# First-phase scores in fp32 on 32x64 parts of the array, and the inverse on all four quarters, in a fused attention kernel

**Profiler page.** How to read it: one execution, slowest core, us unless ns; L and a number is a source line. 1 busy time by engine, 2 the same in 40 slices (tenths; PEclk the granted TensorE clock), 3 DMA queues, 4 the chain that set the end, 5 groups by cost and what they waited for, 6 DMA issues and landing times.

```text
span 2883.8 us, 68093 instructions
## 1 busy us (share of the span) xinstructions
PE 2766.8 (96%) x25872; PEld 2362.1 (82%) x25872; DVE 2067.5 (72%) x3857; ACT 1545.6 (54%) x2677; POOL 1161.1 (40%) x1626
## 2 busy tenths in 40 slices
PE   6999989999999999999999999999999999899997
PEld 5898778987789777898788887888878997689885
DVE  7658956689556885568855788557985579855786
ACT  4545654456544564545654456544665446654455
POOL 5006840068400783007820178201781027800277
PEclk9999999999999999999999999999999999999998
DMA  5012210122101221022210122102220022200011
GB/s 203 2 38 71 88 58 2 38 89 74 53 2 52 76 80 47 2 68 64 77 46 2 67 67 80 41 2 72 71 97 15 2 75 74 96 9 29 32 52 52
DMA packets 84397, 155.69 MB, mean 54 GB/s; under 512 B 8256, under 2 KB 41024, under 8 KB 79680
## 3 DMA queue, kind: packets, MB, share of 16 engines
q1 hardware_dynamic: 81936, 150.76, 15.7%
q10 hardware_dynamic: 2096, 0.14, 0.1%
HBM read 112.33 MB, written 38.54 MB: 52 GB/s over the span
## 4 chain that ended last, share of the span: by engine, by line
PE 60%; POOL 23%; issue 10%; DVE 4%; ACT 2%; POOLq 1%; DMA 0%; DVEq 0%; ACTq 0%
PE WORK L513 8%; PE WORK L514 8%; PE WORK L515 8%; PE EB L662 7%; PE EB L637 5%; POOL PR L480 4%; PE WORK L626 4%; POOL ZB L488 4%; POOL XR L476 3%; POOL RSTD L461 3%; POOL ZB L489 3%; PE SBANK L617 2%; PE SBANK L618 2%; PE SBANK L513 2%; PE WORK L662 2%
## 5 line engine op out<-in xcount | busy, mean ns | idle before, releaser
L480 POOL TENSOR_TENSOR PR<-PR,SM 128x1024 f32<-128x1024 f32 x128 | 243.4, 1905 | 1437.5 <-DVE SM L1118 1436.4
L513 PE MATMUL SBANK<-XH,WQH 128*128 128x256 f32 x1024 | 294.4, 287 | 0.0
L513 PE MATMUL WORK<-WSH,XH 128*128 128x256 f32 x1024 | 292.4, 286 | 0.1
L515 PE MATMUL SBANK<-XH,WQL 128*128 128x256 f32 x1024 | 289.6, 283 | 0.0
L515 PE MATMUL WORK<-WSH,XL 128*128 128x256 f32 x1024 | 289.6, 283 | 0.0
L514 PE MATMUL WORK<-WSL,XH 128*128 128x256 f32 x1024 | 289.5, 283 | 0.0
L514 PE MATMUL SBANK<-XL,WQH 128*128 128x256 f32 x1024 | 289.4, 283 | 0.0
L875 ACT CAST ETB<-WORK 128x512 fp32r<-128x512 f32 x256 | 148.7, 588 | 243.5 <-PE WORK L626 171.2
L797 ACT ACTIVATE KT<-WORK,BIAS 64x512 fp32r<-64x512 f32 x256 | 174.9, 683 | 183.0 <-PE WORK L515 179.6
L990 DVE SCALAR_TENSOR_TENSOR KT<-WORK,BIAS,KT 64x512 fp32r<-64x512 f32 x256 | 192.0, 750 | 106.4 <-ACT KT L797 102.7
L1076 DVE TENSOR_TENSOR ETB<-WORK,ETB 128x512 fp32r<-128x512 f32 x256 | 174.4, 689 | 107.8 <-ACT ETB L875 106.2
(11 more groups left out here) (162 smaller groups left out, 7650.7 us busy)
## 6 DMA issues: line engine op xcount, KB each, us to landing
XRAW<-in_turned_dram SPq DMA_DIRECT2D x64, 512.0 KB, 4.4
XR<-_attn_hidden_states_dram SPq DMA_DIRECT2D x128, 256.0 KB, 2.7
out_dram<-ZB SPq DMA_DIRECT2D x128, 256.0 KB, 2.1
WSH<-wo_split SPq DMA_DIRECT2D x8, 1024.0 KB, 4.9
WSL<-wo_split SPq DMA_DIRECT2D x8, 1024.0 KB, 8.0
WSH<-wv_split SPq DMA_DIRECT2D x7, 1024.0 KB, 5.0
WSL<-wv_split SPq DMA_DIRECT2D x7, 1024.0 KB, 7.1
QRHS<-q_kept SPq DMA_DIRECT2D x8, 512.0 KB, 5.3
```

The lines of the kernel that those rows point to most:

```text
L480: nc.gpsimd.tensor_tensor(pr, pr, SM[:, s, :].rearrange("p (h a) -> p h a", a=1).to_broadcast([P, HEADS, LM]), ALU.mult).then_inc(b_norm, 1)
L513: nc.tensor.matmul(out_ap, lh, rh, start=start, stop=False)
L515: return nc.tensor.matmul(out_ap, ll, rh, start=False, stop=stop)
```

**Timings so far.**

| what | value |
|---|---|
| time, median of 3 runs | 2886.28 us (2884.66 to 2887.98) |
| the profiled execution: time, span | 2885.72 us, 2883.8 us |
| TensorE (PE) busy | 2766.8 us, 96% |
| VectorE (DVE) busy | 2067.5 us, 72% |
| ScalarE (ACT) busy | 1545.6 us, 54% |
| GpSimd (POOL) busy | 1161.1 us, 40% |
| chain that ended last | PE 60%, POOL 23%, issue 10%, DVE 4%, ACT 2% |

**Computes.**

```python
q, k, v = heads(x @ Wqkv + bqkv);  q = q / sqrt(32)
q_l, k_l = means of q, k over 32 tokens each            # 64 landmarks
attn1 = softmax(q @ k_l.T)      # 2048 x 64
attn2 = softmax(q_l @ k_l.T)    # 64 x 64
attn3 = softmax(q_l @ k.T)      # 64 x 2048: the "scores" of the first phase
V = attn2                       # inverse, 6 rounds
for _ in range(6):
    KV = attn2 @ V
    V = 0.25 * V @ (13*I - KV @ (15*I - KV @ (7*I - KV)))
out = attn1 @ (V @ (attn3 @ v)) @ Wout + bout
x = layernorm(x + out)
x = layernorm(x + int8_matmul(quantised x, quantised rhs))
```

**Patch.** Scores: the keys KT are kept once, in fp32, where they were kept as an fp32r value and its rest; ScalarE writes the even head of a pair and VectorE the odd one. A pair's scores are eight fp32 matmuls on 32x64 parts of the array, in place of eight fp32r matmuls on all of it. Inverse: each step puts half of its results into the PIB bank and half into a bank of the ring, from all four 64x64 quarters of the array. The keys of group 1 are computed ahead, as those of group 0 were. All four step tables are new.

```diff
 def ahead(step):
-    return step[0] == "XT" or step[:2] == ("K", 0)
+    return step[0] == "XT" or step[0] == "K" and step[1] < 2
 RING = [s for s in PE_STEPS if s[0] in ("K", "V", "ET", "YT", "AT", "TU") or s[0] == "TR" and s[2] == 0
-        or s[0] == "PINV" and PINV[s[1]] == "A"]
+        or s[0] == "PINV" and s[1]]
...
+            def small(dst, at, left, right, p):
+                for h in range(2):
+                    r, to = slice(64 * h, 64 * h + 64), 64 * h if dst is PIB else 64 - 64 * h
+                    mm = nc.tensor.matmul(dst[to:to + 64, at * LM:(at + 1) * LM], left[r, p, :],
+                                          EYE[r, :] if right is None else right[r, p, :], start=True, stop=True)
+                return mm
...
                     elif kind == "S":
-                        _, p, c = st
-                        pe.wait_ge(k_lo, b * (G * CH) + g * CH + c + 1)
+                        p = st[1]
+                        g, q = p // 2, p % 2
+                        pe.wait_ge(k_act, b * (G * CH) + g * CH + CH)
+                        pe.wait_ge(k_dve, b * (G * CH) + g * CH + CH)
                         if p:
-                            pe.wait_ge(s_exp, b * (PAIRS * CH) + (p - 1) * CH + c + 1)
+                            pe.wait_ge(s_exp, b * (PAIRS * CH) + p * CH)
...
-                        nc.tensor.matmul(SBANK[:, toks], QLH[:, g, cols], KT[:, p % 2, toks], start=True, stop=False)
-                        nc.tensor.matmul(SBANK[:, toks], QLL[:, g, cols], KT[:, p % 2, toks], start=False, stop=True
-                                         ).then_inc(s_ready, 1)
+                        for x in range(2):
+                            for i in range(4):
+                                r = slice(32 * i, 32 * i + 32)
+                                mm = nc.tensor.matmul(SBANK[64 * x:64 * x + 64, i * 512:(i + 1) * 512], QD[r, g, q, :],
+                                                      KT[r, g % 2, q, x * 512:(x + 1) * 512], start=True, stop=True)
+                        mm.then_inc(s_ready, 1)
...
                     elif kind == "PINV":
-                        for left, right, dst in {"KT": [(KN, None, PIB)], "A": [(KN, VTI, PIB), (VTI, KN, w)],
-                                                 "C": [(ATI, T1, PIB)], "E": [(ATI, T2, PIB)],
-                                                 "V": [(T1, VTI, PIB)]}[what]:
...
+                        if what == "KT":
+                            for p in range(PAIRS):
+                                mm = small(PIB, p, KN, None, p)
+                        elif what == "A":
+                            for p in range(PAIRS):
+                                small(PIB, p, KN, VTI, p)
+                                mm = small(w, p, VTI, KN, p)
+                        else:
+                            left, right = {"C": (ATI, T1), "E": (ATI, T2), "V": (T1, VTI)}[what]
+                            for p in range(PAIRS // 2):
+                                small(PIB, p, left, right, p)
+                                mm = small(w, p, left, right, p + PAIRS // 2)
...
 # ScalarE: keys (before: two of these, for q = 0 and 1)
+                nc.scalar.activation(KT[r, g % 2, 0, (c % 2) * 512:(c % 2 + 1) * 512], w[0:64, :], ACT.Identity,
+                                     bias=BIAS[0:64, G + g:G + g + 1]).then_inc(k_act, 1)
 # ScalarE: step V of the inverse (before: one activation of 128x512)
+                            nc.scalar.activation(VTI[:, 0:4, :], PIB[:, 0:256].rearrange("p (q m) -> p q m", q=4),
+                                                 ACT.Identity, scale=0.25)
+                            for h in range(2):
+                                r, back = slice(64 * h, 64 * h + 64), slice(64 - 64 * h, 128 - 64 * h)
+                                ins = nc.scalar.activation(VTI[back, 4:8, :], w[r, 0:256].rearrange("p (q m) -> p q m", q=4),
+                                                           ACT.Identity, scale=0.25)
...
 # VectorE: keys (before: two scalar_tensor_tensor, the rest of the fp32r rounding)
+                nc.vector.tensor_scalar(KT[r, g % 2, 1, (c % 2) * 512:(c % 2 + 1) * 512], w[64:P, :],
+                                        BIAS[64:P, G + g:G + g + 1], None, ALU.add).then_inc(k_dve, 1)
 # VectorE: steps A, C, E of the inverse (before: one scalar_tensor_tensor of 128x512)
+                        if what != "A":
+                            from_eye(out_, slice(0, P), slice(0, 4), PIB, slice(0, P), times)
+                        n = slice(0 if what == "A" else 4, PAIRS)
+                        from_eye(out_, slice(64, P), n, w, slice(0, 64), times)
+                        ins = from_eye(out_, slice(0, 64), n, w, slice(64, P), times)
 # VectorE: maximum and sum of a pair, now over two halves of the partitions
+                        link(nc.vector.tensor_tensor(M2[:], MC[:, 0:2], MC[:, 2:4], ALU.max))
+                        link.note(nc.vector.tensor_scalar(M2S[0:64], M2[64:P], -SCALE, None, ALU.mult))
+                        link(nc.vector.tensor_scalar(M2S[64:P], M2[0:64], -SCALE, None, ALU.mult))
+                        nc.vector.scalar_tensor_tensor(NM3[:, p, :], M2[:], -SCALE, M2S[:], ALU.mult, ALU.min
+                                                       ).then_inc(s_max, 1)
```

More of the change, by code:

```diff
@@ L68 @@
[L68 to L77, removed]
@@ new lines @@
+AV3.1 ET3.3 V1.0 V1.1 V1.2 V1.3 YT2 AV3.2 AV3.3 ET4.0 V1.4 V1.5 V1.6 ET4.1 S5 PINV11 V1.7 K3.3 PINV12 YT3 AV4.0 AV4.1
+ET4.2 PINV13 ET4.3 AV4.2 PINV14 AV4.3 ET5.0 S6 PINV15 ET5.1 PINV16 AV5.0 ET5.2 AV5.1 PINV17 ET5.3 YT4 AV5.2 PINV18
+AV5.3 ET6.0 S7 ET6.1 ET6.2 AV6.0 PINV19 ET6.3 AV6.1 PINV20 AV6.2 AV6.3 YT5 Q0.0 ET7.0 ET7.1 Q0.1 YT6 PINV21 AV7.0
+ET7.2 SI0.0 AV7.1 AV7.2 PINV22 ET7.3 SI0.1 Q1.0 PINV23 AV7.3 Q1.1 TR0.0.0 PINV24 YT7 SI1.0 TR0.0.1 TR0.1.0 TR0.1.1
+MFIN AT0.0 AT0.1 SI1.1 PJ0.0 PJ0.1 Q2.0 Q2.1 TR1.0.0 TR1.0.1 TR1.1.0 TR1.1.1 TU0.0 SI2.0 TU0.1 FF0.0 AT1.0 AT1.1
@@ new lines @@
+SI2.1 FF0.1 PJ1.0 PJ1.1 Q3.0 TR2.0.0 TR2.0.1 Q3.1 TR2.1.0 TR2.1.1 TU1.0 SI3.0 FF1.0 TU1.1 SI3.1 AT2.0 AT2.1 FF1.1
+Q4.0 PJ2.0 PJ2.1 TR3.0.0 TR3.0.1 TR3.1.0 TR3.1.1 Q4.1 AT3.0 AT3.1 SI4.0 TU2.0 SI4.1 TU2.1 FF2.0 FF2.1 PJ3.0 PJ3.1
+Q5.0 Q5.1 TR4.0.0 TR4.0.1 TR4.1.0 TR4.1.1 TU3.0 SI5.0 TU3.1 SI5.1 AT4.0 AT4.1 FF3.0 FF3.1 K0.0 PJ4.0 PJ4.1 TR5.0.0
+TR5.0.1 Q6.0 Q6.1 TR5.1.0 TR5.1.1 TU4.0 TU4.1 SI6.0 FF4.0 AT5.0 AT5.1 SI6.1 FF4.1 PJ5.0 PJ5.1 Q7.0 TR6.0.0 TR6.0.1
+Q7.1 TR6.1.0 TR6.1.1 TU5.0 TU5.1 SI7.0 AT6.0 AT6.1 FF5.0 SI7.1 FF5.1 PJ6.0 PJ6.1 K0.1 K0.2 TU6.0 TR7.0.0 TR7.0.1
@@ new lines @@
+PINV1 K2.1 ET0.3 EXP1.0 EXP1.1 EXP1.2 EXP1.3 K2.2 YC0 ET1.0 ET1.1 PINV4 K2.3 PINV5 ET1.2 EXP2.0 ET1.3 EXP2.1 EXP2.2
+YC1 EXP2.3 ET2.0 ET2.1 K3.0 ET2.2 PINV8 ET2.3 EXP3.0 EXP3.1 EXP3.2 K3.1 K3.2 ET3.0 YC2 EXP3.3 PINV9 ET3.1 ET3.2 ET3.3
+V1.0 V1.1 EXP4.0 EXP4.1 V1.2 V1.3 ET4.0 EXP4.2 EXP4.3 V1.4 V1.5 YC3 V1.6 ET4.1 V1.7 K3.3 PINV12 EXP5.0 ET4.2 EXP5.1
+PINV13 ET4.3 EXP5.2 EXP5.3 YC4 ET5.0 ET5.1 PINV16 ET5.2 EXP6.0 PINV17 ET5.3 EXP6.1 EXP6.2 EXP6.3 YC5 ET6.0 ET6.1
+ET6.2 ET6.3 EXP7.0 EXP7.1 YC6 PINV20 ET7.0 ET7.1 EXP7.2 EXP7.3 Q0.0 PINV21 ET7.2 ET7.3 EX0.0 YC7 Q1.0 EX0.1 TD0.0.0
@@ new lines @@
+PINV24 TD0.1.0 MFIN AD0.0 AD0.1 XT0 EX1.0 EX1.1 XT1 XN0.0 XN0.1 Q2.0 RO0.0 TD1.0.0 RO0.1 QZ0.0 TD1.1.0 QZ0.1 SC0.0
+AD1.0 AD1.1 SC0.1 EX2.0 EX2.1 XN1.0 Q3.0 XN1.1 TD2.0.0 RO1.0 RO1.1 QZ1.0 ON0.0 TD2.1.0 QZ1.1 ON0.1 SC1.0 AD2.0 AD2.1
+EX3.0 SC1.1 EX3.1 ON1.0 XT2 Q4.0 XT3 TD3.0.0 TD3.1.0 XN2.0 XN2.1 RO2.0 AD3.0 AD3.1 RO2.1 QZ2.0 ON1.1 QZ2.1 SC2.0
+EX4.0 SC2.1 EX4.1 XN3.0 XN3.1 Q5.0 RO3.0 TD4.0.0 TD4.1.0 RO3.1 QZ3.0 QZ3.1 ON2.0 ON2.1 AD4.0 AD4.1 SC3.0 SC3.1 XT4
+EX5.0 EX5.1 XT5 K0.0 XN4.0 XN4.1 Q6.0 RO4.0 TD5.0.0 RO4.1 QZ4.0 ON3.0 TD5.1.0 QZ4.1 ON3.1 AD5.0 AD5.1 SC4.0 EX6.0
@@ new lines @@
+K3.3 YC3 YT3 ET4.2 PINV13 ET4.3 PINV14 YC4 ET5.0 M6.0 PINV15 ET5.1 M6.1 M6.2 M6.3 MAX6 ET5.2 PINV17 ET5.3 YT4 PINV18
+YC5 ET6.0 M7.0 M7.1 ET6.1 M7.2 ET6.2 M7.3 PINV19 MAX7 ET6.3 YC6 YT5 ET7.0 ET7.1 YT6 Q0.1 PINV21 ET7.2 SH0.0 PINV22
+ET7.3 SU0.0 SH0.1 PINV23 YC7 SU0.1 Q1.1 YT7 XT0 TD0.0.1 TD0.1.1 MFIN SH1.0 AD0.0 AD0.1 SH1.1 SU1.0 YA0.0 YA0.1 SU1.1
+AM0.0 AM0.1 Q2.1 TD1.0.1 TD1.1.1 XT1 SH2.0 AD1.0 AD1.1 SH2.1 SU2.0 YA1.0 SU2.1 YA1.1 ZS0.0 TD2.0.1 AM1.0 AM1.1 Q3.1
+ZS0.1 TD2.1.1 SH3.0 SH3.1 AD2.0 AD2.1 XT2 ZS1.0 SU3.0 SU3.1 YA2.0 ZS1.1 YA2.1 TD3.0.1 TD3.1.1 AM2.0 Q4.1 AM2.1 AD3.0
@@ L112 @@
+AD3.1 SH4.0 SH4.1 SU4.0 SU4.1 YA3.0 YA3.1 ZS2.0 ZS2.1 AM3.0 AM3.1 Q5.1 TD4.0.1 TD4.1.1 XT3 SH5.0 AD4.0 AD4.1 SH5.1
+XT4 K0.0 SU5.0 SU5.1 YA4.0 YA4.1 XT5 ZS3.0 AM4.0 AM4.1 TD5.0.1 Q6.1 ZS3.1 TD5.1.1 SH6.0 AD5.0 AD5.1 SH6.1 SU6.0 ZS4.0
+YA5.0 YA5.1 SU6.1 AM5.0 AM5.1 TD6.0.1 Q7.1 TD6.1.1 ZS4.1 SH7.0 AD6.0 AD6.1 SH7.1 SU7.0 ZS5.0 YA6.0 YA6.1 SU7.1 AM6.0
+K0.1 K0.2 AM6.1 ZS5.1 TD7.0.1 TD7.1.1 XT6 XT7 AD7.0 AD7.1 YA7.0 ZS6.0 YA7.1 ZS6.1 AM7.0 K0.3 K1.0 AM7.1 K1.1 K1.2
+ZS7.0 ZS7.1 K1.3
 """)
 POOL_STEPS = steps("""
-NO0.0 NO0.1 XT0 BI0.0 BI0.1 NO1.0 YR0.0 YR0.1 NO1.1 BI1.0 BI1.1 RE0.0 RE0.1 NO2.0 YR1.0 YR1.1 NO2.1 ZR0.0 ZR0.1 BI2.0
```

(147 more changed lines are left out.)

118 lines of the change are left out of this document (41 added, 77 removed).

**Outcome.** Run time went down by 3.1%.

The changed kernel takes 2796.06 us (median of 4 runs, 2793.85 to 2801.18) against 2885.78 us: a ratio of 0.9691, 95% interval 0.9674 to 0.9707, or 90 us less. The profiled execution has a span of 2794.1 us.

A forecast was written before the change was run, and what follows sets the result against it. The prediction took TensorE to bound the kernel: 2886 less 55 (scores), 60 (inverse) and 45 (keys moved), plus 25 of new stalls, gives 2751 us. It predicted 2750 us, range 2665 to 2840, faster with chance 0.86.

The forecast's parts named there:

- The bound: Whole kernel: TensorE sets the time, busy 2766.8 of 2883.8 us, and without a break in the first phase.
- Scores, 55 us: Score matmuls: sixteen fp32 pieces on array parts take 1.0 us a pair, not 1.9; 0.9 us saved in 64 pairs.
- Keys moved ahead, 45 us: Group 1 keys, 11 us a batch, move from the saturated first phase into the second phase's tail with idle time: 45 us.
- Inverse, 60 us: Inverse on four quarters: 108 us if pieces start every 22 ns, perhaps nothing if weight loading sets the rate; 60 us taken.
- The worry: Inverse: L764, with half the columns, also needs 35 ns a piece, so weight loading may set the rate.
- Against it, 25 us of new stalls: TensorE stalls 25 us from 18 more shared-bank uses a batch, extra VectorE operations per inverse step, scores waiting for a whole bank.
- The strongest way to a slower kernel: Inverse: quarters gain nothing, 18 ring uses stall TensorE 1.2 us each, 173 us against 100 won; near 2960 us; slower 0.11.

**Why the prediction held, and where its terms were off.**

The forecast was 2750 us, 2665 to 2840, and a gain of 135 us; the kernel took 2796 and gained 90. The main cause of the gain is TensorE work taken out of the first phase, which TensorE had filled without a break: that phase went from 180.7 to 164.7 us a batch. Three parts carry it: scores on parts of the array, the inverse on four quarters, and the keys of group 1 moved ahead into the second phase. With the old inverse the changed kernel slowed by 47 us, with the keys back and the old order behind them by 52, and with every score matmul issued a second time by 53. These add up to 152 us, more than the 90, for a reason that comes last.

To size the parts I count for each matmul only the time by which it lengthens TensorE's busy time, from the records of the eight first phases before and after the change: the scores fell by 64 us (131.0 to 66.9), the inverse by 109 (260.4 to 150.9) and the keys by 83 (264.6 to 181.4).

*The bound.* That TensorE sets the first phase was right, and it still holds after the change, though less strictly: a batch's first phase grew by 6.4 us for 7.0 us of TensorE work when the scores were issued twice, and by 6.8 for 8.8 us when the inverse used two quarters after the other two.

*Scores, 55 us.* Right: one pair of heads keeps TensorE busy for 1.11 us, forecast 1.0, and the count above gives 64 us. (The forecast's own 0.9 us in 64 pairs is 58.) Issuing the new scores twice cost 53 us, which shows that such time counts, and not what the old form would cost.

*Keys moved ahead, 45 us.* Right in size with 52 us, though the forecast took about half of 8 x 11 us without working it out, and not through idle time at the end of the second phase alone. Without those keys and with the old order the second phase takes 175.5 us, with them 178.2; 10.3 us a batch leave the first phase and 2.7 come back, and the head, ahead of the first batch's landmarks, is 8.4 us longer. In the third batch 10.8 us of key matmuls come into the second phase: it is 2.5 us longer, TensorE's idle time falls by 3.9, and its other matmuls take 4.4 us less, at a granted clock of 0.99 in place of 0.96. The order of the second phase belongs to the move: with the keys out and the new order kept, that phase took 180.7 us in one batch, at a clock of 0.94, and the kernel 2901 us. Taking work away from an engine there brought nothing, since the order was made with that work in it.

*Inverse, 60 us.* This was a hedge between 108 us, if four quarters work side by side, and nothing, if loading weights sets the rate. They do work side by side: 32 pieces take 0.68 us in place of 1.15, and the inverse's own matmuls took 109 us less. The worry came from matmuls with 32 columns that were no faster than those with 64 (35 and 36 ns apart). Four quarters go on to 21 ns a piece (0.68 us over 32), so the 35 ns are no limit that the quarters share; what sets them on two quarters was not tried. The Trainium skill, "TensorEngine Tiling (Array Packing)", Key Properties, says that different tiles can execute loads of weights and matmuls in parallel; the 0.68 against 1.15 us agrees. The Trainium skill, "TensorEngine Tiling (Array Packing)", Instruction Overhead, says that a matmul with one column takes as long as one with 60; the 220 and 221 ns that pieces of 32 and 64 columns lasted agree in kind. Had both been weighed, the inverse would have stood nearer to 108 us.

*Against it, 25 us of new stalls.* This is the step that failed: the term was mis-sized by more than three times. TensorE's idle time in the first phase went from 0 to 10.2 us a batch, 81 us. With the old inverse back it is 4.3, so 5.9 us a batch, 47 us, are the price of the new inverse, over two fifths of what four quarters win. The forecast's two reasons were the ring, the two banks that results pass through in turn, and VectorE's added operations, and TensorE did stand at both: over the run, waits for a bank of the ring grew from 1.6 us with the old inverse to 27.9 with the new, and those for VectorE's part of the step before from 9.9 to 22.5. Leaving out two of the three VectorE operations in steps C and E gave back only 8 us, as the waits for the ring stayed at 27.3. A run with fewer ring uses and all else kept was not made, so how much the ring by itself costs stays open.

A second loss was in no term. The three parts took 257 us of TensorE's work out of the first phases, which lost only 209. Of the difference, 9 us is work that moved into the phase: one step of the second phase's scores (SI1.0) now runs ahead of the inverse's last product. Another 37 us are the transposes (ET 16, YT 7), the product with the values (9) and the small matmuls ahead of the inverse steps (5), the same number of matmuls as before. Most of that comes from matmuls that are the first behind something else: in the trace a transpose behind a transpose adds 0.11 us, one right behind a set of matmuls on parts of the array 0.26, and one behind idle time 0.33. In the third batch 14 transposes are of these two dearer kinds, and 6 were before. So the waits, and small sets between the other steps, cost more than the idle time shows.

With the measured sizes the sum closes: 2886 - 257 (work of the three parts) + 9 (moved in) + 37 (dearer matmuls) + 2 (other matmuls) + 81 (idle) + 28 (second phases) + 8 (head) + 2 (end) = 2796 us. It also says why the three runs add up to more than the gain: each leaves a good part of these losses standing. The idle time of a first phase stays at 4.3 us with the old inverse, at 9.3 with the keys back and at 9.6 with the scores issued twice. What stays belongs to what all these runs share, the new order of the steps and the longer chains for the maximum and the sum, or to the simple fact that with less work there is less to hide waits behind; the runs don't separate these. The forecast was 58 us too low for the gain of inverse and scores and 106 too low for losses (56 of idle time, 50 in no term). That these errors partly cancelled was luck: the losses alone would have put the total above the range.

The strongest way to a slower kernel, quarters that gain nothing and 18 ring uses a batch that stall TensorE for 1.2 us each, did not come: quarters gained, and all idle time of TensorE in a first phase was 10.2 us.

**What to carry to other kernels.**

Where an engine is busy without a break, work taken from it pays, but expect a good part back: the in-order waits that it had hidden come to light, and here, with a seventh of the first phase's work gone, they returned 81 of 257 us as idle time and part of another 37 in matmuls that start behind a wait. When small matmuls leave parts of the array unused, look for independent ones for the other parts first, and count what reading two banks in place of one costs the engines that follow. A change of order tuned for one set of work should be undone together with that work: the same keys were worth 105 us with the order kept and 52 us with its own order.

**What the runs showed of the hardware.**

Matmuls issued as two separate groups still overlapped on different quarters: with all of one diagonal issued first, pieces of the second group started 0.30 us after the first group's first, while that group was still running, and a step took 0.98 us, not 1.15.

A transpose that follows a set of matmuls on parts of the array lengthened TensorE's busy time by 0.26 us, against 0.11 behind another transpose: behind the inverse on 64x64 quarters before the change and after it, and behind the scores only in their new form on 32x64 parts (0.26, against 0.11 to 0.16 behind those on the whole array).

TensorE's clock fell at the seam between the phases, where it had not fallen in any batch before the change. Windows of the kernel after, around the end of the inverse:

```profile
863.80:873.80 10.00, 8.85 (x156) 6.63 (x155) 9.38 (x27) 6.87 (x17) 0.00 (x0) 1.00 0.01 2
873.80:883.80 10.00, 7.93 (x117) 7.35 (x118) 6.61 (x21) 4.21 (x11) 0.00 (x0) 1.00 0.01 2
...
903.80:913.80 10.00, 6.09 (x65) 4.32 (x62) 9.30 (x15) 1.53 (x3) 2.57 (x3) 0.83 0.31 114
```

In the last of these the granted clock was 0.83, which mixes the two levels of 2.4 and 1.2 GHz in the stretch. In it TensorE was busy for 6.09 of 10 us, with two waits around the last product (start us, us, instruction, count, idle time before it):

```profile
907.50 0.16 PE L312 MATMUL EB<-SETTLE 128*32 128x1 bf16 x1 [2.03 <-DVE Y L1119]
907.59 1.12 PE L777 MATMUL EB<-Y,VTI 64*64 64x32 f32 x32
910.59 3.48 PE L738 MATMUL WORK<-AT,M 128*64 128x256 f32 x16 [1.88 <-DVE AT L1157]
```

The kernel before has 1.00 at that seam, with TensorE busy for 14.70 and 14.49 of 15 us. Where waits open up, part of the time after them is also run at the lower clock, so a stall can cost more than its own length; how much that is here was not measured. Over the whole execution the clock did not suffer, 0.986 after 0.984, as it fell less often at the end of the second phase.
